# Pairs of state columns, and another order of work at period ends and in the expert loop

**Trace summary.** How to read it: one execution, slowest core, us unless ns; L and a number is a source line. 1 busy time by engine, 2 the same in 40 slices (tenths; PEclk the granted TensorE clock), 3 DMA queues, 4 the chain that set the end, 5 groups by cost and what they waited for, 6 DMA issues and landing times.

```text
span 651.6 us, 9719 instructions
## 1 busy us (share of the span) xinstructions
PE 533.9 (82%) x3239; PEld 422.6 (65%) x3239; DVE 378.5 (58%) x669; ACT 290.5 (45%) x530; POOL 268.0 (41%) x253
## 2 busy tenths in 40 slices
PE   2686778998989778787987789999999977998940
PEld 1463225675657456556864279999999977998940
DVE  3368998769784997673443153345544575465430
ACT  5466016632931263127331075456544666664430
POOL 2022433333242545351152442545554465556444
PEclk9979779999997988898996789999999998999995
DMA  7541321233222142005014223323433255434321
GB/s 231 151 136 63 115 80 65 67 105 100 87 85 77 66 134 77 16 24 172 2 33 161 107 98 84 54 39 98 119 44 52 33 169 182 133 100 104 51 37 22
DMA packets 40916, 58.18 MB, mean 89 GB/s; under 512 B 6677, under 2 KB 27178, under 8 KB 40746
## 3 DMA queue, kind: packets, MB, share of 16 engines
q1 hardware_dynamic: 31498, 47.07, 21.9%
q0 software_dynamic: 9376, 10.57, 9.2%
HBM read 46.67 MB, written 12.26 MB: 90 GB/s over the span
## 4 chain that ended last, share of the span: by engine, by line
PE 22%; issue 13%; DMA 8%; POOL 5%; DVE 2%; ACT 1%; POOLq 1%; DVEq 0%; ACTq 0%
DMA landing<-normed_rows,row_in 6%; POOL out_dram L573 2%; PE up_ps L352 2%; PE ring L608 2%; PE up_ps L354 2%; PE up_ps L353 2%; DMA out_dram<-y_out,row_out 2%; POOL routing_table L534 2%; PE ring L352 1%; PE ring L353 1%; PE res_ps L354 1%; PE mix_ps L354 1%; PE ring L354 1%; PE res_ps L353 1%; PE mix_ps L352 1%
## 5 line engine op out<-in xcount | busy, mean ns | idle before, releaser
L526 POOL TENSOR_TENSOR qs<-state,q_sb 128x512 f32<-128x512 f32 x64 | 81.9, 1280 | 189.1 <-DVE state L1311 189.1
L573 POOL DMA_INDIRECT out_dram<-y_out,row_out x42 | 80.6, 1919 | 90.1 <-DVE y_out L1616 77.5
L1311 DVE TENSOR_TENSOR_SCAN state<-decay,kv 128x512 f32<-128x512 f32 x64 | 78.8, 1232 | 1.3 <-POOL qs L526 1.3
L1299 DVE TENSOR_TENSOR kv<-vrep,k_sb 128x512 f32<-128x512 f32 x64 | 74.1, 1159 | 2.6
L1224 ACT CAST hidT<-hid 128x1024 fp32r<-128x1024 f32 x42 | 42.1, 1050 | 70.0 <-PE res_ps L354 63.5
L560 POOL DMA_INDIRECT landing<-normed_rows,row_in x48 | 49.6, 1032 | 25.7 <-POOL row_in L557 17.1
L534 POOL DMA_INDIRECT routing_table<-record,where x32 | 36.6, 1143 | 51.3 <-DVE where L1437 43.4
L352 PE MATMUL up_ps<-xT,ew 128*128 128x256 f32 x168 | 49.3, 294 | 9.8 <-DVE xT L1587 8.1
L1601 DVE TENSOR_TENSOR hidT<-hid,hidT 128x1024 fp32r<-128x1024 f32 x42 | 49.7, 1224 | 12.7 <-ACT hidT L1224 12.7
L352 PE MATMUL ring<-ew,hidT 128*128 128x256 f32 x168 | 48.5, 289 | 2.7 <-DVE hidT L1601 2.7
L1080 ACT ACTIVATE act<-up_ps 128x512 f32<-128x512 f32 x24 | 14.3, 597 | 79.4 <-PE up_ps L354 79.4
(11 more groups left out here) (234 smaller groups left out, 1384.3 us busy)
## 6 DMA issues: line engine op xcount, KB each, us to landing
vrep<-v_rows SPq DMA_DIRECT2D x64, 256.0 KB, 3.2
raw_e<-in_L_ffn_fc_w_dram SPq DMA_DIRECT2D x16, 1024.0 KB, 5.7
xin<-in_L_attn_x_dram SPq DMA_DIRECT2D x4, 512.0 KB, 5.2
v_rows<-vT SPq DMA_DIRECT2D x8, 256.0 KB, 3.1
out_dram<-x SPq DMA_DIRECT2D x4, 512.0 KB, 2.9
normed_rows<-x SPq DMA_DIRECT2D x4, 512.0 KB, 3.2
raw<-in_L_attn_W_dram SPq DMA_DIRECT2D x2, 704.0 KB, 8.2
b_bc<-in_L_ffn_fc_b_dram SPq DMA_DIRECT2D x1, 1024.0 KB, 5.5
```

What stands on the lines that cost most here:

```text
L526: nc.gpsimd.tensor_tensor(qs[d % QS][:], state[d % 2][:], q_sb[b % 2][:], ALU.mult).then_inc(qs_ready, 1)
L573: nc.gpsimd.indirect_dma_start(out=out_rows, out_offset=bass.IndirectOffsetOnAxis(ap=row_out[:, h:h + 1], axis=0), in_=y_out[:, h, :], in_ ...
L1299: V.tensor_tensor(kv[d % 2][:], vrep[n % NR][:], k_sb[b % 2][:], ALU.mult).then_inc(kv_ready, 1)
L1311: V.tensor_tensor_scan(state[d % 2][:], decay[b % 2][:], kv[d % 2][:], 0.0, ALU.mult, ALU.add).then_inc(state_ready, 1)
```

**Old kernel.**

| | us |
|---|---|
| median of three runs | 658.19 |
| profiled execution | 653.33 |
| its span | 651.6 |
| PE busy | 533.9 (82%) |
| DVE busy | 378.5 (58%) |
| ACT busy | 290.5 (45%) |
| POOL busy | 268.0 (41%) |

**Computes.**

```python
def step(S, inp):                       # one scan per column d of the head
    qt, kt, vt, gt = inp
    S = S * jnp.exp(gt)[..., None] + kt[..., None] * vt[..., None, :]
    ot = jnp.einsum('bhk,bhkd->bhd', qt, S)
    return (S, ot)
...
x = x + o @ Wo
xn2 = rmsnorm(x, ln2_w)
x = x + jax.nn.silu(xn2 @ W1) * (xn2 @ W3) @ W2
...
top_val, top_idx = jax.lax.top_k(logits, K)          # 2 of 8 experts
h = jax.nn.gelu(xf @ w1 + b1, approximate=False)     # per expert
y = h @ w2 + b2
acc + y * w[:, None]
```

**Modification.** Every sequence still is one unit of four tiles (`UNITS`), so shapes stay as they were. There are four kv buffers and eight state buffers where there were two of each, and the products of columns n+2 and n+3 are formed ahead of the scan of an even column n. At the end of a period the last down projection goes ahead of the last sum over keys, and the filling matmuls are put otherwise. The slot numbers are read at f = 1 and not in `place` at f = 2. In the expert stage `weigh` goes ahead of `hand_over`; the loop of GpSimd ends one tile sooner, and no tile is fetched between the last two; the last tile adds its bias and weighs half by half.

```diff
-        kv = [s1(f"kv{i}", [P, L]) for i in range(2)]
-        state = [s1(f"state{i}", [P, L]) for i in range(2)]
+        kv = [s1(f"kv{i}", [P, L]) for i in range(4)]
+        state_all = s1("state_all", [P, HD, L // 2])
...
+            if UNITS[u] == TT:
+                i = 2 * (d % (HD // 2))
+                return state_all[:, i:i + 2, :].rearrange("p i t -> p (i t)")
...
@@ GpSimd
-            with pool.Fori(1, last) as i:
+            with pool.Fori(1, last_but_one) as i:
                 for h in range(PAIR):
                     add_rows(i, h)
                 fetch(i + 4)
             for h in range(PAIR):
-                add_rows(last, h)
-            settled(pool, gathered, 16 * PAIR * (last + 4))
-            settled(pool, added, 16 * PAIR * (last + 1))
+                add_rows(last_but_one, h)
+            for h in range(PAIR):
+                add_rows(last_but_one + 1, h)
+            settled(pool, gathered, 16 * PAIR * (last_but_one + 4))
+            settled(pool, added, 16 * PAIR * (last_but_one + 2))
@@ TensorE
-                    elif f == MB and p < B:
-                        if head >= 0:
-                            pe.wait_ge(act1_ready, MB * p)
-                            keep_busy(up_ps[0][:], 6)
+                    elif f == MB + 1 and p < U:
+                        keep_busy(up_ps[0][:], 5)
                         sum_keys(p, 3)
                         keep_busy(up_ps[0][:], 3)
-                    elif f == MB + 1 and p < B:
                         head_var(p)
@@ VectorE
-                late(dve, state_ready, n - 1)
-                V.tensor_tensor(kv[d % 2][:], vrep[n % NR][:], k_sb[b % 2][:], ALU.mult).then_inc(kv_ready, 1)
+                late(dve, state_ready, n - 3)
+                w = WIDTH[b]
+                V.tensor_tensor(kv[n % 4][:, 0:w], vrep[n % NR][:, 0:w], k_sb[b % 2][:, 0:w], ALU.mult).then_inc(kv_ready, 1)
...
                     key_value(0, 0)
-                if n + 1 < HD * B:
-                    key_value((n + 1) // HD, (n + 1) % HD)
+                    key_value(0, 1)
+                if n % 2 == 0:
+                    for ahead in (n + 2, n + 3):
+                        if ahead < HD * U:
+                            key_value(ahead // HD, ahead % HD)
                 if d == 0:
                     dve.wait_ge(decay_ready, b + 1)
                 dve.wait_ge(kv_ready, n + 1)
-                late(dve, qs_ready, n - 1)
+                late(dve, qs_ready, n - 3)
...
                     elif f == 1:
+                        if routed >= 0:
+                            numbers(routed)
                         step(10)
...
                 hid_low(start)
-                hand_over(start + 2)
                 if e > 0:
                     weigh(lasts[e - 1])
+                hand_over(start + 2)
...
                         hid_low(i + 1)
+                        weigh(i)
                         hand_over(i + 3)
-                        weigh(i)
-            add_bias(lasts[E - 1], E - 1)
-            weigh(lasts[E - 1])
+            for h in range(PAIR):
+                add_bias(lasts[E - 1], E - 1, [h])
+                weigh(lasts[E - 1], [h])
```

More of the change, by code:

```diff
@@ L48, in build @@
     ORDER = [m * DB + q for m in range(2) for q in list(range(0, DB, 2)) + list(range(1, DB, 2))]
+    UNITS = [4, 4, 4, 4]
+    U = len(UNITS)
+    T0 = [sum(UNITS[:u]) for u in range(U + 1)]
+    WIDTH = [P * n for n in UNITS]
     x_rows = x.rearrange("b l d -> (b l) d")
@@ L56, in build @@
     normed_tiles = normed_dram.rearrange("(n p) d -> p n d", p=P)
[L57 removed]
+    v_dram = [nc.dram_tensor(f"v_rows{b}", [2 * P, WIDTH[b]], F32, kind="Internal").ap() for b in range(U)]
     table_dram = nc.dram_tensor("routing_table", [P * E * COLS, 4], I32, kind="Internal").ap()
@@ L80, in build @@
         oT_ps = [mix_ps[:, 2 * m:2 * m + 2, :].rearrange("p t d -> p (t d)") for m in range(2)]
+        first_of = [T0[u] * P % L == 0 for u in range(U)]
         x3_ps = [up_ps[kb][:] for kb in range(KB)]
@@ L87, in build @@
         B1_C, LN1_C, LN2_C, BK_C, BG_C = 0, E * FB, E * FB + KB, E * FB + 2 * KB, E * FB + 2 * KB + 1
-        bounds = sb("bounds", [P, 2, E + 1], I32)
+        bounds = sb("bounds", [P, 3, E + 1], I32)
         eps = sb("eps", [P, 1])
@@ L317, in build @@
         v_stored = [sem(f"v_stored{m}") for m in range(2)]
-        ld_xs = [sem(f"ld_x{i}") for i in range(B)]
+        ld_xs = [sem(f"ld_x{i}") for i in range(U)]
         ld_b2 = sem("ld_b2")
@@ L379, in first_tile @@
             most = 2 * T // TILE + MIN_TILES * E
-            return eng.value_load(bounds[0:1, less, e:e + 1], min_val=MIN_TILES - less, max_val=most)
+            return eng.value_load(bounds[0:1, less, e:e + 1], min_val=MIN_TILES * e - less, max_val=most)
         block = ctx.enter_context(nc.Block())
@@ L446, in _ @@
                 spread_v(0, d)
-            load(3)
+            for b in range(3, U):
+                load(b)
             sp.dma_start(w2[:, 0:MB - 1, :],
@@ L458, in _ @@
             sp.dma_start(table_view, fill[:]).then_inc(filled, 16)
-            for p in range(B):
+            for p in range(U):
                 for d in range(NR, HD):
@@ L536, in write_record @@
                     in_=record[:, k, t, :], in_offset=None).then_inc(recorded, 16)
-                if j == 2 * TT - 1 and b + 1 < B:
-                    pool.wait_ge(recorded, 16 * 2 * TT * (b + 1))
+                if j == 2 * UNITS[b] - 1 and b + 1 < U:
+                    pool.wait_ge(recorded, 16 * 2 * T0[b + 1])
                     pool.sem_inc(record_free, 1)
             pool.sem_inc(record_free, 1)
-            for p in range(B):
+            for p in range(U):
                 for d in range(HD):
                     query(p, d)
-                    if p >= 3 and d < 2 * TT:
+                    if p >= 3 and d < 2 * UNITS[p - 3]:
                         write_record(p - 3, d)
-            for b in range(B - 3, B):
-                for j in range(2 * TT):
+            for b in range(U - 3, U):
+                for j in range(2 * UNITS[b]):
                     write_record(b, j)
-                    if b == B - 1:
+                    if b == U - 1:
                         pool.sem_inc(scattered, 1)
@@ L585, in _ @@
             fetch(3)
-            last = first_tile(pool, E, less=1)
+            last_but_one = first_tile(pool, E, less=2)
             for h in range(PAIR):
@@ L624, in low_rank @@
                 for kb in range(KB):
-                    last = product(ring[0][:], [w[:, kb].rearrange("p r c -> p (r c)") for w in wkg1],
-                                   [z[:, kb, :] for z in znT], kb == 0, kb == KB - 1)
+                    last = product(ring[0][:, 0:WIDTH[b]], [w[:, kb].rearrange("p r c -> p (r c)") for w in wkg1],
+                                   [z[:, kb, 0:WIDTH[b]] for z in znT], kb == 0, kb == KB - 1)
                 last.then_inc(kg1_ps, 1)
@@ L632, in queries @@
                 for kb in range(KB):
-                    last = product(ring[1][:], [w[:, 0, kb, :] for w in wqk], [z[:, kb, :] for z in znT],
+                    last = product(ring[1][:, 0:WIDTH[b]], [w[:, 0, kb, :] for w in wqk], [z[:, kb, 0:WIDTH[b]] for z in znT],
                                    kb == 0, kb == KB - 1)
@@ L645, in keys @@
                 for kb in range(KB):
-                    last = product(ring[1][:], [w[:, 1, kb, :] for w in wqk], [z[:, kb, :] for z in znT],
+                    last = product(ring[1][:, 0:WIDTH[b]], [w[:, 1, kb, :] for w in wqk], [z[:, kb, 0:WIDTH[b]] for z in znT],
                                    kb == 0, kb == KB - 1)
@@ L659, in values @@
                 for kb in range(KB):
-                    last = product(v_out(b)[m][:],
+                    last = product(v_out(b)[m][:, 0:WIDTH[b]],
                                    [w[:, kb, m * DB:(m + 1) * DB, :].rearrange("p d h -> p (d h)") for w in wv],
-                                   [z[:, kb, :] for z in znT], kb == 0, kb == KB - 1)
+                                   [z[:, kb, 0:WIDTH[b]] for z in znT], kb == 0, kb == KB - 1)
                 last.then_inc(v_ps, 1)
@@ L675, in gates @@
                 for kb in range(KB):
-                    last = product(ring[m][:],
+                    last = product(ring[m][:, 0:WIDTH[b]],
                                    [w[:, kb, m * DB:(m + 1) * DB, :].rearrange("p d h -> p (d h)") for w in wg],
-                                   [z[:, kb, :] for z in znT], kb == 0, kb == KB - 1)
+                                   [z[:, kb, 0:WIDTH[b]] for z in znT], kb == 0, kb == KB - 1)
                 last.then_inc(g_ps, 1)
@@ L717, in out_proj @@
                     pe.wait_ge(og_ready, 2 * b + m + 1)
-                    for t in range(TT):
+                    for t in range(UNITS[b]):
                         last = nc.tensor.matmul(res_ps[:, t, :], ogT[:, m, t * P:(t + 1) * P], wo[:, m, :],
@@ L730, in mlp_turn @@
```

(85 more changed lines are left out.)

327 lines of the change are left out of this document (171 added, 156 removed).

**After the run.** Faster: a run takes 5.0% less time than it did.

| | before | after |
|---|---|---|
| median, us | 657.72 (655.32 to 660.73) | 625.76 (621.47 to 627.05) |
| ratio, 95% interval | | 0.9501 (0.9439 to 0.9562) |
| profiled execution, us | 653.33 | 621.47 |
| its span, us | 651.6 | 619.7 |

The change takes 32 us off, where 18 were forecast; 625.76 us lies under the range given. The profiled execution after is the lowest of its four (621.47 us), and that of before, 653.33 us, lies under all four of its runs, so single traces are some microseconds off the medians.

The account below looks back on a forecast made before the run. The expert stage was taken to bound the kernel late through a loop over landings, not TensorE. Terms of 10 (loop), 5 (end) and 3 us (attention stage) summed to 18 off 658.2, so 640 us, 8 in 10 between 631 and 651.

Parts of the forecast that it names:

- Weighing ahead of the hand-over takes the landing out of the loop of the expert stage: Expert stage, late loop: with weigh first, the landing leaves it; about 1.1 us off each of nine rounds, some 10 us.
- The end of the expert stage, with one landing less to wait for and no gather between the last tiles: Expert stage's end: VectorE's 5.02 us landing wait and the gather between the last two tiles go, 5 us together.
- The pairs should give little, because the two engines take turns and their summed work stays: Attention stage, VectorE and GpSimd: paired products and scans only reorder the same summed work, so little gain.
- The earlier slot numbers: Attention stage: earlier read removes at most TensorE's single 3.1 us wait; with the down projection term, about 3 us.
- The last down projection ahead of the last sum over keys: Attention stage: removes at most VectorE's two waits of 4.2 us; with the slot numbers, half on the path, about 3 us.
- The way to the other side: Attention stage: GpSimd's products queue, key sums come later, TensorE's waiting eats the loop's gain: 662 us; slower by over 0.5%, 0.05.

Follow-up runs that it names:

- the changed kernel beside it: The changed kernel run again with nothing undone, on the same chip as the run with the sum over keys before the last down projection: 627.21 us.
- the kernel with one column ahead: Changed kernel with products formed one column ahead of the scan instead of in pairs, four kv buffers and looser waits kept: 631.42 us.

**Why the prediction was right in direction and short in size.**

The kernel went from 657.7 to 625.8 us; 640 us were forecast, with a range from 631 to 651. The main cause of the 32 us is the attention stage, where VectorE's columns are the largest part: with the old products and scans put back alone the kernel took 638.5 us, 12 above the changed kernel's 626.5 (the middle of two medians, 625.8 and 627.2). The next is the weighing ahead of the hand-over in the expert loop: with the hand-over put first alone it took 634.8 us, 8.3 above.

- **Weighing ahead of the hand-over takes the landing out of the loop of the expert stage (10 us forecast): right.** Nine rounds of weighing, scatter, gather, landing and hand-over took 115.2 us before and 103.1 after, 12.1 less (107.0 and 8.2 in a second execution). A round of 11.5 us is now about as long as TensorE takes for a tile, 11.35 us. With the hand-over put first again the rounds took 116.7 us. VectorE's wait for landings fell from 37.5 to 13.2 us, and went back to 36.4.
- **The end of the expert stage, with one landing less to wait for and no gather between the last tiles (5 us forecast): the term was over-sized.** The wait of 5.02 us at the last landing lies within the nine rounds and was counted twice. From the last weighing but one to the end of the span it was 18.65 us (632.95 to 651.6) and is 17.1 (602.61 to 619.7): 1.6 us for the gather left out and the halves weighed singly, which no run undid alone.
- **The pairs should give little, because the two engines take turns and their summed work stays: this step failed.** The turns are there: in the tight stretch a product of VectorE takes 0.66 us ahead of GpSimd's product and 1.79 us behind it. The Trainium skill's page "SBUF — State Buffer", section "Who interferes with whom", says that a VectorE instruction with two inputs in SBUF contends with a GpSimd instruction that reads SBUF, and calls the ports that they share an exclusive lock. The trace agrees, on both sides, as GpSimd's product goes from 1.27 to 1.63 us where VectorE is first. But the sum of the work was not the column's length. Before, with two kv buffers, each product waited for the scan just ended and began 0.10 us behind it; with four, it begins 0.08 us ahead of the scan's recorded end. In the tight stretch a column fell from 3.03 us to 2.79 with the buffers and looser waits alone and to 2.77 in pairs. Where VectorE's columns set the pace, 0.24 us a column were to be had, 15 us at most over all 64. By the medians the buffers and looser waits alone hold 7.1 of the 12 us (638.5 to 631.4 us, good to a few microseconds). Whether the other 5 belong to the pairing is open: the medians say so, and no trace shows where.
- **The earlier slot numbers (at most the single wait of 3.1 us): the term was under-sized.** With the numbers read late again the kernel took 632.8 us, 6.3 more. TensorE then idles 2.6 us, the granted clock is 0.53 behind it, and matmuls stand 0.43 us apart instead of 0.23: one column took 7.98 us instead of 3.64, and these 4.3 us are shown in the trace; the other 2 are within the scatter of runs. The kernel before had the same, 0.55 for 6.4 us behind its wait. The prediction priced the wait, and not the clock that the wait costs.
- **The last down projection ahead of the last sum over keys (half of two waits of 4.2 us): the waits were misread, and the size stays open.** The two waits were 1.27 and 2.90 us. The larger stands in the last period, which has no sum over keys to move, and is 2.90 us after the change too. But with the old order alone put back the kernel took 631.7 us, 4.5 more than the changed kernel beside it, with two intervals that overlap. There VectorE waited 3.14 us and 1.27 us for the down projection in places where the changed kernel doesn't wait, and in that execution the granted clock was 0.57 for 11.9 us behind an idle of 1.9 us on TensorE.
- **The way to the other side, products of GpSimd that queue up behind paired scans and delay the sums over keys: did not come.** In the kernel before, TensorE's weight loads for these sums waited 14.6 us for GpSimd's products between 150 and 350 us, and after the change 8.9 us.

**What to carry to other kernels.**

Where two engines take turns, as VectorE and GpSimd do here, the sum of their work is only a lower bound for the period: look also at what each waits for between its turns, above all a buffer that the instruction just ahead frees; more buffers there took 0.24 us off a column in the tight stretch and, by the medians, 7 us off the kernel. A wait of TensorE in a dense stretch is to be priced with the matmuls behind it at the lower clock: here 2.6 us of waiting made a column 4.3 us longer, and the kernel 6.3 us by the medians. Before a wait is counted as gain, see whether the change reaches the place where it stands. And where a chain is a loop, see that a term for its end isn't part of a round already counted.

**What the runs showed of the hardware that was not expected.**

In the tight stretch, the turns between VectorE and GpSimd go to the one that was kept waiting. In the kernel with one column ahead, GpSimd's product becomes ready during VectorE's 0.66 us product, waits it out, and then runs ahead of the scan that VectorE has next, which takes 2.28 us instead of 1.21, in eight columns on end. VectorE, with instructions one behind the other and no gap recorded between them, does not keep GpSimd out there.

Two executions of the same changed kernel differ in the attention stage alone by 5 us (first turn at 356.5 and 361.4), with mean granted clocks of 0.937 and 0.922 over the whole span. Terms of a few microseconds can't be read from one pair of traces.
